# Attention values: one stationary tile with two passes, and the low part of the first column on GpSimd and in passes of its own

## The chip, the cores and the metric

The kernel runs on one core of a Trainium2 chip. The metric is the device time of one execution in microseconds. The same program was run three times before the change; the median counts. One more execution was taken with the hardware profiler, and all rows below come from it.

## The reference

A network of two layers is computed on tokens x of shape (2, 2048, 256): a linear attention, a mixture of 16 experts, a softmax attention and a mixture of 64 experts, each behind a layer norm and each added to x. The change lies in the softmax attention, which has 2 batches with 16 heads of 64 columns and 2048 tokens:

```python
q = rope((h @ w_down_q.T) @ w_up_q.T)          # b, 16 heads, 2048, 64
k = rope((h @ w_down_kv.T) @ w_up_k.T)
v = (h @ w_down_kv.T) @ w_up_v.T
scores = einsum('bhqd,bhkd->bhqk', q, k) / 8
attn = softmax(scores)
out = einsum('bhqk,bhkd->bhqd', attn, v)
out = out @ w_out.T + x
```

Everything is float32. The kernel keeps that precision on TensorE by splitting each operand into a high part, rounded to the matmul's format (fp32r), and a low part, the rest. A product is then the sum of high times high, high times low and low times high.

## The kernel before

`softmax_attention` goes through 32 heads, two (hh = 0, 1) for each of 16 pairs. A head has 4 query blocks (NQB) of 512 queries (QB) and 16 key chunks (KC) of 128 keys. The unit of the loop is a slot: one query block against two key chunks. A block has 8 slots (PER), a head 32 (SLOTS). Each engine runs its own program, in the order in which it is written, and waits for counting semaphores. Slot n costs:

- TensorE, `scores(n)`: for each of two chunks two matmuls, keys against queries (L1792, with the low parts of queries in the other half of the contraction) and a second one (L1793) that also subtracts each query's stabiliser through two extra rows. They fill a buffer of 128x1024 in PSUM, `ps_s`, of which there are two.
- ScalarE, `pair`: two exponentials of that buffer over 1024 columns, `pf` in full float32 (L1740) and `ph` rounded to fp32r (L1741). There are four buffers (NP) of each.
- `low_part`: `pl = pf - ph`, the first 512 columns on VectorE (L1657), the other 512 on GpSimd (L1594).
- TensorE, `values(n)`: for each of the two chunks three matmuls of 512 columns into `ps_v`: vh x ph, vl x ph and vh x pl (L1809 to L1811). vh holds the high part of the values and ones in column 64, so that row 64 of the result is the softmax's denominator; vl holds the low part.
- TensorE, `products(j)`, and VectorE, `maxima(j)`: the same keys against rearranged queries into `ps_u`, and the maximum over them, 13 slots (PAHEAD) ahead, for the stabilisers. After each 8th maximum `stabilisers` (L1644, L1649, L1651) runs three operations on four columns, and SP copies their two rows (`nmh`, `nml`) into the key and query tiles (`rows`, L1497).

TensorE's order within slot n is scores of slot n+2, the first chunk's values, products 13 slots ahead, the second chunk's values. VectorE's order is `low_part(n+1)`, in four slots of a head a `cut_low` (L1625, the high part of the next head's queries and keys), the maximum 13 ahead, and behind the cut a `take_low` (L1632, the low part). In slots 16 to 23 GpSimd also splits the next head's values (`split_values` L1581, `low_values` L1587). ScalarE also copies a finished block's 65 rows out of PSUM (`output`, L1723) in slot 2 of the next block, and gathers the queries of the next head (`gather_queries`, L1732) in slot 6. SP, the queue that issues DMAs, stores that result (`store_o`, L1502 and L1504), loads the next head's tiles and places the low parts.

The scores' wait is what frees a score buffer: `scores(n+2)` waits for ScalarE's rounded exponential of slot n:

```python
if j == 0:
    pe.wait_ge(s["p_ready"], g * SLOTS + (n + 1))
```

Before attention, in the stage `project`, SP's `first_head` loads the first head's tiles, the values among them, into space of a weight tile (`wup`, L1169).

## Time and profile before

| | us |
|---|---|
| median of three runs | 4279.99 |
| lowest and highest of them | 4273.54, 4281.08 |
| the profiled execution | 4285.43 |
| its span on the core | 4283.7 |
| its mean granted TensorE clock | 0.951 of full speed |

In the span TensorE is busy 91% of the time, VectorE 84%, ScalarE 62%, GpSimd 52%. Attention fills the time from 926 to 3783 us; the projection stage lies ahead of it, from about 640 us. Engines are named PE (TensorE matmul), PEld (its weight load), DVE (VectorE), ACT (ScalarE), POOL (GpSimd) and SP (the DMA queue). Matmuls overlap, so the time of one in a row is longer than the distance between two starts; the same holds, by some 0.09 us, for instructions of ScalarE and VectorE that wait for nothing. A row of the windows gives the stretch and its length, and then the busy times of PE, PEld, DVE, ACT and POOL in this order. An idle time in brackets comes with what ended it.

### The profile page before, as it was taken

How to read it: one execution, taken by the hardware profiler on the slowest of the kernel's cores; microseconds unless marked ns; L12 is line 12 of the kernel's file. 1: busy time of each engine (PE TensorE's matmuls, PEld its weight loads, DVE VectorE, ACT ScalarE, POOL GpSimd, SP SyncE). 2: the span in 40 equal slices, each digit the busy share in tenths (PEclk: the TensorE clock that was granted, in tenths of full speed). 3: DMA queues.
4: the chain of work that ended last, by engine and by line, in shares of the span. 5: the costliest groups of instructions: out<-in, count | busy, mean ns of one | idle time of the engine just before them, and what ended most of it. 6: DMA issues, size and time to landing. Idle time of an engine off the chain costs nothing. (4 is left out here: it accounts for less than half of the span.)

```text
span 4283.7 us, 54989 instructions
## 1 busy us (share of the span) xinstructions
PE 3888.7 (91%) x17786; PEld 2966.0 (69%) x17786; DVE 3604.2 (84%) x4517; ACT 2638.7 (62%) x3523; POOL 2219.8 (52%) x1837
## 2 busy tenths in 40 slices
PE   7949978769999999999999999999999999989563
PEld 4635545548888888888888888888888888867321
DVE  7845558769999999999999999999999999946511
ACT  6613334337777777777777777777777777732221
POOL 2547756745555555555555555555555555520163
PEclk9969989979999999999999999999999999989776
DMA  7223446842233222332223322233222232056296
GB/s 265 58 51 63 66 99 237 272 133 56 51 70 66 56 56 50 69 67 56 56 50 66 72 55 59 50 63 74 53 59 51 61 76 52 15 169 211 86 238 166
DMA packets 335314, 388.13 MB, mean 91 GB/s; under 512 B 141516, under 2 KB 263185, under 8 KB 322483
## 3 DMA queue, kind: packets, MB, share of 16 engines
q1 hardware_dynamic: 310966, 358.28, 32.9%
q0 software_dynamic: 24064, 26.32, 3.6%
q8 instruction: 146, 2.39, 0.2%
q14 instruction: 138, 1.13, 0.1%
HBM read 236.66 MB, written 117.79 MB: 83 GB/s over the span
## 5 line engine op out<-in xcount | busy, mean ns | idle before, releaser
L1594 POOL TENSOR_TENSOR at_pl<-at_pf,at_ph 128x512 fp32r<-128x512 f32 x1024 | 1330.9, 1300 | 1325.1 <-ACT at_ph L1741 1324.9
L1740 ACT ACTIVATE at_pf<-at_ps_s 128x1024 f32<-128x1024 f32 x1024 | 1052.0, 1027 | 729.1 <-PE at_ps_s L1793 729.1
L1657 DVE TENSOR_TENSOR at_pl<-at_pf,at_ph 128x512 fp32r<-128x512 f32 x1024 | 1350.7, 1319 | 22.2 <-ACT at_ph L1741 22.2
L1639 DVE TENSOR_REDUCE at_mx<-at_ps_u 128x2 f32<-128x1024 f32 x1016 | 1240.3, 1221 | 13.3 <-PE at_ps_u L1777 10.1
L1741 ACT ACTIVATE at_ph<-at_ps_s 128x1024 fp32r<-128x1024 f32 x1024 | 1045.3, 1021 | 0.0
L1809 PE MATMUL at_ps_v<-at_ph,at_vh 128*128 128x512 f32 x2048 | 811.3, 396 | 0.2 <-POOL at_pl L1594 0.2
L1811 PE MATMUL at_ps_v<-at_pl,at_vh 128*128 128x512 f32 x2048 | 808.8, 395 | 0.0
L1810 PE MATMUL at_ps_v<-at_ph,at_vl 128*128 128x512 f32 x2048 | 807.7, 394 | 0.0
L1809 PEld LDWEIGHTS at_ps_v<-at_ph,at_vh 128*128 128x128 f32 x2048 | 387.5, 189 | 92.1 <-POOL at_pl L1594 0.6
L1810 PEld LDWEIGHTS at_ps_v<-at_ph,at_vl 128*128 128x128 f32 x2048 | 388.2, 190 | 90.8
L1811 PEld LDWEIGHTS at_ps_v<-at_pl,at_vh 128*128 128x128 f32 x2048 | 385.1, 188 | 90.7
L1793 PE MATMUL at_ps_s<-at_q,k 66*128 66x512 f32 x1024 | 408.7, 399 | 0.0
L1793 PE MATMUL at_ps_s<-at_q,at_k 66*128 66x512 f32 x1024 | 408.3, 399 | 0.0
L1792 PE MATMUL at_ps_s<-q,k 128*128 128x512 f32 x1024 | 405.0, 395 | 2.7 <-DVE at_mx L1639 2.4
L1792 PE MATMUL at_ps_s<-at_q,at_k 128*128 128x512 f32 x1024 | 405.4, 396 | 0.0
L1777 PE MATMUL at_ps_u<-k,at_qp 128*128 128x512 f32 x1008 | 317.5, 396 | 33.1 <-DMA at_q<-at_low 31.9
L1777 PE MATMUL at_ps_u<-at_k,at_qp 128*128 128x512 f32 x1024 | 320.5, 394 | 0.0
L1777 PEld LDWEIGHTS at_ps_u<-k,at_qp 128*128 128x128 f32 x1008 | 189.5, 188 | 81.6 <-issue 32.3
L1792 PEld LDWEIGHTS at_ps_s<-q,k 128*128 128x128 f32 x1024 | 195.0, 190 | 47.3 <-DVE at_mx L1639 3.1
L1793 PEld LDWEIGHTS at_ps_s<-at_q,at_k 66*128 66x128 f32 x1024 | 193.4, 189 | 47.0
L1793 PEld LDWEIGHTS at_ps_s<-at_q,k 66*128 66x128 f32 x1024 | 195.0, 190 | 44.0
L1777 PEld LDWEIGHTS at_ps_u<-at_k,at_qp 128*128 128x128 f32 x1024 | 192.2, 188 | 47.2 <-DVE at_mx L1639 0.2
(276 smaller groups left out, 4926.0 us busy)
## 6 DMA issues: line engine op xcount, KB each, us to landing
wgu<-Wgu_in SPq DMA_DIRECT2D x64, 384.0 KB, 6.1
qT<-pj_rot SPq DMA_DIRECT2D x32, 512.0 KB, 5.4
vT<-pj_vo SPq DMA_DIRECT2D x16, 1024.0 KB, 5.8
kT<-pj_rot SPq DMA_DIRECT2D x32, 512.0 KB, 3.2
k<-kT SPq DMA_DIRECT2D x32, 512.0 KB, 9.9
q<-qT SPq DMA_DIRECT2D x32, 512.0 KB, 9.6
at_q<-at_low SPq DMA_DIRECT2D x128, 128.0 KB, 2.3
at_k<-kT SPq DMA_DIRECT2D x32, 512.0 KB, 10.2
```

Source lines behind the costliest of these rows:

```text
L1594: pool.tensor_tensor(pl[:, n % NP, at], pf[:, n % NP, at], ph[:, n % NP, at].bitcast(F32), ALU.subtract).then_inc(s["pl2_ready"], 1)
L1639: dve.tensor_reduce(mx[:, qb % 2, 2 * i:2 * i + 2], maxima_at(base, j)[:, 0:2], X, ALU.max).then_inc(s["u_max"], 1)
L1657: dve.tensor_tensor(pl[:, n % NP, at], pf[:, n % NP, at], ph[:, n % NP, at].bitcast(F32), ALU.subtract)\
L1740: act.activation(pf[:, n % NP], ps_s[:, n % 2], ACT.Exp, scale=DH ** -0.5)
L1741: act.activation(ph[:, n % NP], ps_s[:, n % 2], ACT.Exp, scale=DH ** -0.5)\
L1777: m = pe.matmul(maxima_at(base, j)[:, w], tile, k1[hh][:, kb * QB:(kb + 1) * QB], start=True, stop=True)
L1792: pe.matmul(out, k1[hh][:, ks], q1[hh][:, qs], start=True, stop=False)
L1793: m = pe.matmul(out, k2[hh][0:MROW + 2, ks], q2[hh][0:MROW + 2, qs], start=False, stop=True)
L1809: pe.matmul(out, vh[:, hh, c], ph[:, n % NP, keys], start=c == 0, stop=False)
L1810: pe.matmul(out, vl[:, hh, c], ph[:, n % NP, keys], start=False, stop=False)
L1811: m = pe.matmul(out, vh[:, hh, c], pl[:, n % NP, keys], start=False, stop=c == KC - 1)
```

## The change

**Values.** One stationary tile `va` of 128 columns takes the place of `vh` and `vl`: columns 0 to 63 hold the high part, column 64 ones, columns 65 to 127 the low parts of value columns 1 to 63. A chunk's values are two matmuls, va x ph and va x pl. Rows 0 to 63 of the result then are the high sums, row 64 the denominator, rows 65 to 127 what the low parts of columns 1 to 63 add. One low column, that of value column 0, has no room in the tile.

**Last low column.** Of a block's 16 chunks nine (the odd ones and chunk 14) take it in a third matmul of their own, with the tile `vx` (`own_product`). For the other seven (chunks 0, 2, ..., 12) GpSimd multiplies `ph` with the low value of that column and adds up (`first_sums`): 11 operations of 128x512 a block. ScalarE does the product for chunks 4 and 10 (`scale_first`), behind the exponentials of slots 2 and 5. A matmul with the tile `first` (`fold`) adds the sum over the partitions, in slot 0 of the next block.

**Output.** ScalarE copies all 128 rows (`o_all`) and then rows 64 to 127 with a scale that clears row 64 (`o_lo`), both in slot 2 of the next block. GpSimd adds them (`whole`) in slot 3, and SP stores after that.

**Exponentials and low part.** ScalarE computes `ph` first, waits for its completion, and then writes the full exponential over the scores in PSUM; the tile `pf` is gone. VectorE's `low_part` subtracts all 1024 columns, one input in PSUM and one in SBUF. GpSimd has no part in it, and takes over `take_low` for all heads but the first one (in slots 8, 10, 12 and 14). The scores of slot n+2 now wait for `low_part` of slot n.

**Values' load.** The first head's values are loaded in attention, behind its low parts, and the raw load and the values of the second head come behind `rows(0, 0, 0)`.

```diff
-                self.vf0 = self.wup[:, 2].rearrange("p (k d) -> p k d", d=DH)
-                    sp.dma_start(self.vf0, self.vT[0, :, :, 0:DH]).then_inc(s["head_in"], 16)
-                sp.wait_ge(s["head_in"], 16 * 7)
+                sp.wait_ge(s["head_in"], 16 * 6)
...
+        BY_ACT = (4, 10)
+        SUMS = PER - 1
+        NX = 2 * PER - SUMS
+        TAIL = 3
...
+            def own_product(c):
+
+                if c == KC - 2:
+                    return NX - 1
+                return c // 2 if c % 2 == 1 else None
+
+            def sums_before(n):
+
+                return n // PER * SUMS + sum(own_product(c) is None for c in range(2 * (n % PER)))
...
                 def store_o(pr, hh, qb):
-                    sp.wait_ge(s["o_ready"], pr * (2 * NQB) + (hh * NQB + qb + 3))
+                    sp.wait_ge(s["o_added"], pr * (2 * NQB) + (hh * NQB + qb + 1))
...
                     low_parts(0, 0, i)
+                load_v(0, 0)
+                rows(0, 0, 0)
                 load_raw(0, 1)
                 load_v(0, 1)
-                rows(0, 0, 0)
...
+                    pool.tensor_copy(va[:, hh, at, 0:DH], vf[:, hh, at]).then_inc(s["vh_ready"], 1)
+                    pool.tensor_tensor(va[:, hh, at, DH + 1:], vf[:, hh, at, 1:], va[:, hh, at, 1:DH].bitcast(F32), ALU.subtract)\
...
-                def low_part(g, n):
-                    pool.wait_ge(s["p_ready"], g * SLOTS + (n + 3))
-                    stand_alone(pool, s["turns"])
-                    at = slice(QB, 2 * QB)
-                    pool.tensor_tensor(pl[:, n % NP, at], pf[:, n % NP, at], ph[:, n % NP, at].bitcast(F32),
-                                       ALU.subtract).then_inc(s["pl2_ready"], 1)
+                def first_column(g, hh):
+                    if g > 1:
+                        pool.wait_ge(s["sums"], TAIL + (g - 1) * NQB * SUMS)
+                    pool.wait_ge(s["vh_ready"], g * NQB + NQB)
+                    pool.tensor_tensor(vl0[:, hh].unsqueeze(2), vf[:, hh, :, 0:1], va[:, hh, :, 0:1].bitcast(F32), ALU.subtract)\
+                        .then_inc(s["vl0_ready"], 1)
+
+                def own_products(g, hh):
+                    pool.wait_ge(s["vl0_ready"], g + 1)
+                    pool.tensor_copy(vx[:, hh, 0:NX - 1, 0:1], vl0[:, hh, 1::2].unsqueeze(2)).then_inc(s["vx_ready"], 1)
+                    pool.tensor_copy(vx[:, hh, NX - 1:, 0:1], vl0[:, hh, KC - 2:KC - 1].unsqueeze(2)).then_inc(s["vx_ready"], 1)
+
...
+                def first_sums(g, hh, n):
+
+                    qb, c2 = n // PER, n % PER
+                    if n == 0:
+                        pool.wait_ge(s["vl0_ready"], g + 1)
+                    pool.wait_ge(s["p_ready"], g * SLOTS + (n + 1))
+                    for j in range(2):
+                        c = 2 * c2 + j
+                        if own_product(c) is not None:
+                            continue
+                        p = ph[:, n % NP, j * QB:(j + 1) * QB].bitcast(F32)
+                        low0 = vl0[:, hh, c:c + 1].broadcast_to([P, QB])
+                        done = g * NQB * SUMS + sums_before(n) + j
+                        scaled = (g * NQB + qb) * (SUMS - 3) + c // 2 - sum(b < c for b in BY_ACT)
+                        if done > 0:
+                            pool.wait_ge(s["sums"], TAIL + done)
+                        if c == 0:
+                            pool.tensor_tensor(acc[:], p, low0, ALU.mult).then_inc(s["sums"], 1)
+                            continue
+                        if c in BY_ACT:
+                            add = parta[:, BY_ACT.index(c)]
+                            pool.wait_ge(s["scaled_act"], (g * NQB + qb) * 2 + BY_ACT.index(c) + 1)
+                        else:
+                            add = part[:, scaled % 2]
+                            pool.tensor_tensor(add, p, low0, ALU.mult).then_inc(s["scaled"], 1)
+                            pool.wait_ge(s["scaled"], scaled)
+                        if c < KC - 4:
+                            to = acc[:]
+                        else:
+                            if g * NQB + qb > 1:
+                                pool.wait_ge(s["fold_done"], g * NQB + qb - 1)
+                            to = accr[:, qb % 2]
+                        pool.tensor_tensor(to, acc[:], add, ALU.add).then_inc(s["sums"], 1)
+
+                def whole(g, qb):
+
+                    pool.wait_ge(s["o_ready"], 4 + 2 * (g * NQB + qb + 1))
+                    pool.tensor_tensor(o_st[:, qb % 2], o_lo[:, qb % 2], o_all[0:DH, qb % 2], ALU.add).then_inc(s["o_added"], 1)
 
                 def head(pr, hh, prepare):
                     g, nxt = pr * 2 + hh, pr * 2 + (hh + 1)
                     for n in range(SLOTS):
-                        if n + 1 < SLOTS or prepare:
-                            low_part(g, n + 1)
+                        first_sums(g, hh, n)
+                        if n % PER == 3 and g * NQB + n // PER > 0:
+                            whole((g * NQB + n // PER - 1) // NQB, (n // PER - 1) % NQB)
+                        if not prepare:
+                            continue
+                        i = n - 8
+                        if 0 <= i < 2 * NQB and i % 2 == 0:
+                            take_low(nxt, 1 - hh, i // 2)
                         i = n - SLOTS // 2
...
+                        if i == 2 * NQB:
+                            first_column(nxt, 1 - hh)
+                        if i == 2 * NQB + 1:
+                            own_products(nxt, 1 - hh)
...
+                whole(HEADS - 1, NQB - 1)
...
+                    if base > 0:
+                        dve.wait_ge(s["low_ready"], base * NQB + (i - 1))
...
-                    dve.wait_ge(s["p_ready"], g * SLOTS + (n + 3))
-                    at = slice(0, QB)
-                    dve.tensor_tensor(pl[:, n % NP, at], pf[:, n % NP, at], ph[:, n % NP, at].bitcast(F32), ALU.subtract)\
+                    dve.wait_ge(s["p_ready"], g * SLOTS + (n + 1))
+                    dve.wait_ge(s["pf_ready"], g * SLOTS + (n + 1))
+                    if n >= NP or not isinstance(g, int) or g > 0:
+                        dve.wait_ge(s["pv_done"], g * SLOTS + (n + 1))
+                    dve.tensor_tensor(pl[:, n % NP], ps_s[:, n % 2], ph[:, n % NP].bitcast(F32), ALU.subtract)\
                         .then_inc(s["pl_ready"], 1)
-                        if cutting:
-                            take_low(nxt, 1 - hh, i // 2)
...
-                    act.wait_ge(s["pv_done"], g * SLOTS + ((qb + 1) * PER + NP))
+                    act.wait_ge(s["fold_done"], g * NQB + qb + 1)
                     act.wait_ge(s[f"o{qb % 2}_out"], g * 64 + (32 * (qb // 2) + 32))
-                    act.activation(o_st[:, qb % 2], ps_v[0:DH + 1, qb % 2], ACT.Copy).then_inc(s["o_ready"], 1)
+                    act.activation(o_all[:, qb % 2], ps_v[:, qb % 2], ACT.Copy).then_inc(s["o_ready"], 1)
+                    act.activation(o_lo[:, qb % 2], ps_v[DH:P, qb % 2], ACT.Copy, scale=others[DH:P]).then_inc(s["o_ready"], 1)
...
+                def scale_first(g, hh, n):
+
+                    c, b = 2 * (n % PER), BY_ACT.index(2 * (n % PER))
+                    if n < PER:
+                        act.wait_ge(s["vl0_ready"], g + 1)
+                    if g * NQB + n // PER > 0:
+                        act.wait_ge(s["sums"], TAIL + (g * NQB + n // PER - 1) * SUMS + c // 2 + 1)
+                    act.activation(parta[:, b], ph[:, n % NP, 0:QB].bitcast(F32), ACT.Copy, scale=vl0[:, hh, c:c + 1])\
+                        .then_inc(s["scaled_act"], 1)
+
                 def pair(pr, last=False):
                     for n in range(2 * SLOTS):
                         act.wait_ge(s["s_full"], pr * (2 * SLOTS) + (n + 1))
                         act.wait_ge(s["pv_done"], pr * (2 * SLOTS) + (n + 1))
-                        act.activation(pf[:, n % NP], ps_s[:, n % 2], ACT.Exp, scale=DH ** -0.5)
+                        act.wait_ge(s["sums"], TAIL + pr * (2 * NQB * SUMS) + sums_before(n - NP + 1))
                         act.activation(ph[:, n % NP], ps_s[:, n % 2], ACT.Exp, scale=DH ** -0.5)\
                             .then_inc(s["p_ready"], 1)
+                        act.wait_ge(s["p_ready"], pr * (2 * SLOTS) + (n + 1))
+                        act.activation(ps_s[:, n % 2], ps_s[:, n % 2], ACT.Exp, scale=DH ** -0.5)\
+                            .then_inc(s["pf_ready"], 1)
+                        if 2 * (n % PER) in BY_ACT:
+                            scale_first(pr * 2 + n // SLOTS, n // SLOTS, n % SLOTS)
...
-                        pe.wait_ge(s["p_ready"], g * SLOTS + (n + 1))
+                        if g > 0 or n > 1:
+                            pe.wait_ge(s["pl_ready"], g * SLOTS + (n - 1))
...
+                            pe.wait_ge(s["vx_ready"], 2 * (g + 1))
                         if c2 == 0:
-                            pe.wait_ge(s["o_ready"], g * NQB + (qb + 1))
+                            pe.wait_ge(s["o_ready"], 2 * (g * NQB + (qb + 1)))
                         pe.wait_ge(s["pl_ready"], g * SLOTS + (n + 1))
-                    else:
-                        pe.wait_ge(s["pl2_ready"], g * SLOTS + (n + 1))
                     c = 2 * c2 + j
                     out, keys = ps_v[:, qb % 2], slice(j * QB, (j + 1) * QB)
-                    pe.matmul(out, vh[:, hh, c], ph[:, n % NP, keys], start=c == 0, stop=False)
-                    pe.matmul(out, vl[:, hh, c], ph[:, n % NP, keys], start=False, stop=False)
-                    m = pe.matmul(out, vh[:, hh, c], pl[:, n % NP, keys], start=False, stop=c == KC - 1)
+                    pe.matmul(out, va[:, hh, c], ph[:, n % NP, keys], start=c == 0, stop=False)
+                    m = pe.matmul(out, va[:, hh, c], pl[:, n % NP, keys], start=False, stop=False)
+                    if own_product(c) is not None:
+                        m = pe.matmul(out, vx[:, hh, own_product(c)], ph[:, n % NP, keys], start=False, stop=False)
                     if j == 1:
                         m.then_inc(s["pv_done"], 1)
+
+                def fold(block_):
+
+                    pe.wait_ge(s["sums"], TAIL + (block_ + 1) * SUMS)
+                    pe.matmul(ps_v[:, block_ % 2], first[:], accr[:, block_ % 2], start=False, stop=True).then_inc(s["fold_done"], 1)
...
+                        if n % PER == 0 and g * NQB + n // PER > 0:
+                            fold(g * NQB + n // PER - 1)
...
+                fold(HEADS * NQB - 1)
```

## Rows read from the trace of the kernel before

**Rows 1.** The page's first part: busy time, share of the span, instructions.
```profile
PE 3888.7 (91%) x17786; PEld 2966.0 (69%) x17786; DVE 3604.2 (84%) x4517; ACT 2638.7 (62%) x3523; POOL 2219.8 (52%) x1837
```

**Rows 2.** Windows of attention and of one head; busy us (instructions), granted clock, DMA share, GB/s.
```profile
926.00:3783.00 2857.00, 2856.72 (x12250) 2313.15 (x12248) 2806.37 (x2666) 2156.09 (x2296) 1555.49 (x1271) 1.00 0.27 57
...
2000.00:2089.30 89.30, 89.30 (x385) 72.36 (x384) 88.38 (x84) 67.46 (x73) 48.72 (x40) 1.00 0.28 59
```

**Rows 3.** The page's groups: line, tiles, count, busy us, mean ns, idle before.
```profile
L1809 PE MATMUL at_ps_v<-at_ph,at_vh 128*128 128x512 f32 x2048 | 811.3, 396 | 0.2 <-POOL at_pl L1594 0.2
```

**Rows 4.** Timeline of one slot: start us, us, engine, line, [idle before <-releaser].
```profile
2000.43 0.39 PE L1792 MATMUL at_ps_s<-q,k 128*128 128x512 f32 x1
...
2000.88 1.29 POOL L1594 TENSOR_TENSOR at_pl<-at_pf,at_ph 128x512 fp32r<-128x512 f32 x1 [1.50 <-ACT at_ph L1741]
...
2001.08 1.64 DVE L1657 TENSOR_TENSOR at_pl<-at_pf,at_ph 128x512 fp32r<-128x512 f32 x1
...
2001.56 1.03 ACT L1740 ACTIVATE at_pf<-at_ps_s 128x1024 f32<-128x1024 f32 x1 [0.85 <-PE at_ps_s L1793]
...
2002.48 1.02 ACT L1741 ACTIVATE at_ph<-at_ps_s 128x1024 fp32r<-128x1024 f32 x1
...
2002.73 1.23 DVE L1639 TENSOR_REDUCE at_mx<-at_ps_u 128x2 f32<-128x1024 f32 x1
```

**Rows 5.** The line of VectorE's subtraction: ns min/median/max.
```profile
L1657 DVE TENSOR_TENSOR at_pl<-at_pf,at_ph x1024: 675/1641/1717, 923.7 to 3780.0; 128x512 fp32r<-128x512 f32 x171
```

**Rows 6.** Timeline of the stabilisers' operations beside GpSimd's.
```profile
1785.69 1.29 POOL L1594 TENSOR_TENSOR at_pl<-at_pf,at_ph 128x512 fp32r<-128x512 f32 x1 [0.70 <-ACT at_ph L1741]
...
1785.99 0.17 DVE L1644 TENSOR_REDUCE at_mg<-at_mx 128x4 f32<-128x16 f32 x1
...
1786.27 0.74 DVE L1649 TENSOR_SCALAR at_nmh<-at_mg 128x4 fp32r<-128x4 f32 x1
...
1786.95 0.73 POOL L1587 TENSOR_TENSOR at_vl<-wup,at_vh 128x256 fp32r<-128x256 f32 x1
...
1787.05 0.65 DVE L1651 SCALAR_TENSOR_TENSOR at_nml<-at_mg,at_nmh 128x4 fp32r<-128x4 f32 x1
```

**Rows 7.** Timeline before attention: GpSimd waits for its own result.
```profile
893.45 0.95 POOL L1587 TENSOR_TENSOR at_vl<-wup,at_vh 128x256 fp32r<-128x256 f32 x1 [0.18 <-POOL at_vh L1581]
```

**Rows 8.** ScalarE's groups of instructions by line.
```profile
L1723 ACT ACTIVATE at_o_st<-at_ps_v 65x512 f32<-65x512 f32 x128 | 75.9, 593 | 2.9 <-PE at_ps_v L1811 2.9
...
L1732 ACT ACTIVATE at_qp<-q 128x512 fp32r<-128x512 f32 x64 | 71.7, 1124 | 13.0 <-PEq L213 13.0
...
L1026 ACT ACTIVATE ex_xgT<-ex_ps_t 128x256 f32<-128x256 f32 x80 | 30.6, 382 | 40.0 <-PE ex_ps_t L972 40.0
...
L1052 ACT ACTIVATE ex_y<-ex_ps_y,ex_wt 128x256 f32<-128x256 f32 x80 | 37.9, 474 | 174.6 <-issue 152.0 <-PE ex_ps_y L1000 20.3 <-DMA x_odd<-ex_y,ex_ent 1.4
```

**Rows 9.** Projection stage, L1252 (ns min/median/max), then its timeline beside GpSimd's.
```profile
L1252 DVE TENSOR_TENSOR pj_t<-pj_ps_e,pj_rope x128: 1190/1215/1227, 655.9 to 871.8; 128x1024 f32<-128x1024 f32 x128
...
704.08 4.61 DVE L1252 TENSOR_TENSOR pj_t<-pj_ps_e,pj_rope 128x1024 f32<-128x1024 f32 x4
...
704.90 1.29 POOL L1281 TENSOR_TENSOR pj_rot<-pj_t 128x512 f32<-128x512 f32 x1
```

**Rows 10.** Timeline at the end of attention, TensorE after a stall.
```profile
3780.78 0.50 PE L1809 MATMUL at_ps_v<-at_ph,at_vh 128*128 128x512 f32 x1
```

**Rows 11.** The lines of the stabilisers: ns min/median/max.
```profile
L1649 DVE TENSOR_SCALAR at_nmh<-at_mg x128: 170/727/818, 913.5 to 3754.6; 128x4 fp32r<-128x4 f32 x128
...
L1651 DVE SCALAR_TENSOR_TENSOR at_nml<-at_mg,at_nmh x128: 161/164/660, 913.8 to 3755.4; 128x4 fp32r<-128x4 f32 x128
```

**Rows 12.** The line of the cuts: ns min/median/max, first and last start.
```profile
L1625 DVE TENSOR_SCALAR at_cut<-at_raw x64: 412/415/422, 948.5 to 3649.4; 128x512 uint32<-128x512 uint32 x64
```

**Rows 13.** Timeline of SP's queue before attention, then the DMA issues.
```profile
901.03 0.60 SPq L1472 DMA_DIRECT2D at_raw<-qT  x1
...
at_vf<-vT SPq DMA_DIRECT2D x16, 512.0 KB, 8.7
```

62 lines of the change are left out of this document (37 added, 25 removed).

## The prediction

> **What bounds the kernel now.** I read the page's busy line first, then the windows of the attention stage, then single turns of its loop in the timeline. TensorE is busy 91% of the span [rows 1], and 100% of the 2857 us of attention, at a granted clock of 1.00 [rows 2]. A slot, the unit of that loop, works on one query block against two key chunks: two ScalarE exponentials over 128x1024, one subtraction of the low part on VectorE and one on GpSimd, one maximum on VectorE, and 12 matmuls of 512 columns. There are 1024 slots (32 heads of 4 blocks of 8 slots), as the x2048 of one of the value passes says at two a slot [rows 3]; 2857/1024 = 2.79 us a slot, and 2.79/12 = 0.233 us a matmul. In a head of 89.3 us VectorE is busy 88.4, ScalarE 67.5, GpSimd 48.7 [rows 2]. So TensorE alone sets the pace, with VectorE right behind. What makes VectorE long is a lock. In the slot at 2000 us its subtraction of two SBUF tiles takes 1.64 us because a GpSimd subtraction (1.29 us) started 0.20 us earlier: it ends 0.55 us after GpSimd's end, work that alone takes 0.68 [rows 4, 5].
>
> **What each engine has to do afterwards, per block of 8 slots.**
> TensorE: scores 4 and maxima 2 a slot stay, values fall from 6 to 4, plus 9 own products and 1 fold: 8x10+10 = 90 instead of 96 matmuls. 6x0.233 = 1.40 us saved, 20.94 left. A slot is 11 matmuls (2.56), slots 0 and 7 have 12 (2.79).
> ScalarE: 8 pairs of exponentials; the second now waits for the first's end, so a pair occupies 1.02+0.04+0.93 = 1.99 instead of 1.85 (0.93 is the distance between starts in rows 4; 0.04 is taken from VectorE's wait on itself, 1787.01 to 1787.05 in rows 6; 0.18, GpSimd's wait on itself in rows 7, is the other bound). Query gather about 1.02. Output: the first copy 0.59, the second with a scale pointer about 0.69 (a pointer adds 0.09: 474 against 382 ns on the same size); two scalings at 0.69 [rows 8]. In starts: 15.9+1.0+0.5+0.6+1.2 = 19.2.
> GpSimd: 11 operations of 128x512 for the sum (5 products, 6 sums), 1 `whole`, 1 `take_low` per block, at 1.29 each, and the splitting of the values, (48.7-32x1.29)/4 = 1.9 a block. Its wait on its own previous result costs 0.18 [rows 7], and in some 7 of them none can be hidden: 13x1.29+1.9+1.3 = 20.0. It may lag some 7 us (ScalarE overwrites a `ph` buffer 4 slots later), so an average below the block's time costs nothing.
> VectorE: `low_part` is one 128x1024 subtraction with one side in PSUM. The trace has just that shape: 1215 ns, 1.15 from start to start, while GpSimd works next to it [rows 9]. The maximum is 1.23 and, started over like the rest, 1.14 from start to start. 8x2.28 = 18.2; stabilisers 0.60 without waits (0.17, 0.17, 0.16 and gaps) [rows 6, 11]; one `cut_low` 0.34 (0.41 less the overlap). Sum 19.2 plus lock waits; the old `take_low` (1.3) is gone from it.
> By sums alone TensorE would remain the bound.
>
> **The new loop.** Before, a score buffer was free when ScalarE had read it. Now the second exponential stands in it until VectorE has subtracted, and `scores(n+2)` waits for `low_part(n)`. Let t be the start of scores for slot n. ScalarE starts 1.13 later (2000.43 to 2001.56), its first result is there at 2.15, the second at 3.22, VectorE starts at 3.25 and ends at 4.47, TensorE can go on at 4.52. Two slots take 5.12, so the slack is 0.60 and steady slots are TensorE's. Once a block it isn't enough. I walk from t0, the start of slot 0 (scores for slot 2):
> - Behind the exponentials of slot 2 ScalarE has the scaling and both output copies: 3.12+0.60+0.50+0.60 = 4.82. The scores of slot 3 are ready at 2.79+1.13 = 3.92. That is 0.90 late. Before, only one copy of 0.50 stood there.
> - `low_part(3)` can start at 4.82+2.12 = 6.94. VectorE's order is `low_part(3)`, maximum, stabilisers, `low_part(4)`: starts 6.94, 8.08, then 9.22+0.60+w = 9.82+w, end 11.04+w. TensorE needs it for slot 4 at 2.79+3x2.56 = 10.47. It starts at 11.09+w: 0.62+w is lost. Each restart costs 0.1 (0.50 instead of 0.39 [rows 10]).
> - After that slot VectorE is 0.28 ahead of what is needed, and the scaling of slot 5 and the gather of slot 6 (0.4 late) stay inside the slack. So the loss comes once a block.
>
> w is the time that the two small stabiliser operations wait for GpSimd. The trace has both ends: `nmh` takes 170 ns alone and 818 at most, `nml` 161 and 660 [rows 11]. At 1786.27 `nmh` ends with the GpSimd subtraction, and `nml` then waits for the next GpSimd operation, which had already begun (1786.95+0.73 = 1787.68; it ends 1787.70) [rows 6]. After the change GpSimd works some 85 to 90% of the time. From the same start its order is product 6.02 to 7.31, sum 7.49 to 8.78, `whole` to 10.0, product of slot 4 to 11.26; `nmh`, wanted at 9.54, waits for `whole`, and `nml` for the product: w = 1.4. With `take_low` in between (block 1 of a head) it is 1.8, with the value splits 0.95. If GpSimd lags by an unrelated time, `nmh` waits 0.57 in the mean, `nml` 1.2 in about half of the cases: 1.2. Bounds are 0 (GpSimd idle or in its 0.18 us gap) and 2.4 (two whole operations). I take 1.25.
> The Trainium skill (SBUF — State Buffer, "Who interferes with whom") has the shared port pair held by the first comer for its whole instruction, taken by `tensor_scalar` in a two-port mode and by two SBUF inputs, not by one input in SBUF. By it w stays as above; if port time were shared instead, four elements would cost next to nothing, w be 0 and the time 4229. Rows 6 (0.74 against 0.17 us) speak for the rule.
>
> **Cuts.** Four a head, in iterations 7, 9, 11, 13. 410 to 420 ns before, never locked, since the subtraction in front had outwaited GpSimd [rows 12]. The first two fall into free time; the third follows the stabilisers and costs its lock wait, 0.6 in the mean, the fourth 0.3, with restarts about 1.0 a head, 0.25 a block (bounds 0 and 0.6).
>
> **Ends.** At the start the vf load follows the last low part (before, the raw load stood there at 901.03) and lands 8.7 later [rows 13]; the four splits take some 7 us, so they end about 917, ahead of the first values at 926, and are hidden by the first maxima; without that cover each us shows. Memsets are shorter by about 1 us. The raw load now waits on SP behind `rows(0,0,0)`, which comes with the first 8 maxima, some 10 us later, and is needed at the first cut at 948.5 [rows 12]: free. At the end a fold, a second copy and `whole` come on the path: 0.3+0.6+1.5, and the first slots wait for `low_part` (1.2). Sum +3 (bounds 0 and 6).
> `store_o` waits for `whole`, some 5 us later than before, and holds the rows DMA behind it on SP to about t0+11; those rows are wanted at t0+17. Free, with 3 us of cover after a landing of 2.
>
> **The sum.** Per block -1.40+0.62+0.10+0.25+w = -0.43+w; with w = 1.25 +0.82, on 126 full blocks +103, ends +3: +106 us. The profiled execution took 4285.4 (span 4283.7), which gives 4391; the median of the timed runs lies 5.4 lower: **4386**. Own range of this case, w from 0.6 to 2.0: 4304 to 4481.
>
> The Trainium skill (ScalarE: Activation LUTs, "Step-by-step: what each stage is for") says that ScalarE writes PSUM faster than SBUF. No row here has such a write. By it the second exponential, and so `low_part`, would come earlier, by an amount that the page does not give; 0.1 us would take about 13 us off the sum.
>
> **Rivals.**
> 1. Slower by GpSimd instead: if its own waits and VectorE's locks bring its 13 operations from some 1.4 to 1.7 us each, a block is 13x1.7+1.9 = 24.0 us, 1.7 above the 22.3 of now: 126x1.7 = +214, 4497. It decides once GpSimd needs more than 22.7 a block. Against: its operations of this size take 1.29 to 1.30 us in each row [rows 4, 6, 9]. 0.08.
> 2. Faster, loop with little lock: GpSimd has lag or gaps such that w is 0.0 to 0.35 and the cuts are hidden. Per block -0.68+w, -0.5 in the mean: 126x0.5 = -63+3, 4220; `nml` had a median of 164 ns before, but with GpSimd half idle. 0.22.
> 3. Faster, TensorE sets the pace all through: -1.40x126+3 = -173, 4107. For it: all other sums are below 20.94. Against: the 0.90 us of ScalarE and the single 0.60 of slack. 0.08.
> 4. Gains and waits cancel (w about 0.4): 4280. 0.07.
> 5. That VectorE's 1024-element subtraction locks with GpSimd, so that the change doesn't unlock anything: VectorE would need more than 1.3 us more a slot. Rows 9 exclude it; below 0.01.
>
> **Chances.** This case 0.55. A measurement of this kernel tells about 0.2% (9 us) from no change. Slower is this case less its low tail of 0.03, and rival 1: 0.60. Same is rival 4 and most of that tail, 0.09; faster rivals 2 and 3 and the rest, 0.31. The range leaves out rival 3, the upper half of rival 1 and the top of this case: 4170 to 4480.
>
> **What would show it.** In the trace after: 90 matmuls a block; no idle of TensorE in slots 1 to 2 and 6 to 7, and a gap in front of the scores for slot 6 of each block (start of slot 4), released by VectorE's `low_part`; `nmh` and `nml` with means well above 0.6 and 0.3 us, together 1.3 to 2; `low_part` near 1215 ns; GpSimd's 128x512 operations at 1.29; heads of about 92 us. Wrong, if the stabilisers stay short (then rival 2), if TensorE shows no idle (rival 3), or if ScalarE or TensorE wait for GpSimd's sums (rival 1).

## The result and the profile after

The changed kernel takes 4391.83 us in the median (4391.32 to 4392.69, four runs), the kernel before 4277.13 (4273.54 to 4281.08, four runs, the three of before and one more): 1.0268 times as long, 95% interval 1.0256 to 1.028. The forecast was 4386. The profiled execution has a span of 4390.9 us, 107.2 more than before's 4283.7. One of the ten executions of e5 below took 17475 us, and its ratio leaves that one out.

The page's busy line, then the windows of the attention and of one head (the columns of [rows 2]):

```profile
PE 3800.1 (87%) x17018; PEld 2790.6 (64%) x17018; DVE 3455.5 (79%) x4393; ACT 2988.0 (68%) x3907; POOL 2765.2 (63%) x2572
```
```profile
926.00:3895.00 2969.00, 2755.71 (x11444) 2130.05 (x11442) 2651.05 (x2534) 2499.17 (x2672) 2096.11 (x1993) 1.00 0.26 55
2000.00:2092.00 92.00, 85.58 (x353) 66.55 (x352) 81.95 (x80) 77.74 (x84) 64.16 (x62) 0.98 0.28 58
```

TensorE has 768 matmuls fewer (six in each of 128 blocks), and no engine is full now: in the attention TensorE was busy for the whole window [rows 2], now for 2755.7 of 2969 us. Where it idles stands in the page's groups (columns of [rows 3]; the last number is the idle time before the group):

```profile
L1746 DVE TENSOR_TENSOR at_pl<-at_ps_s,at_ph 128x1024 fp32r<-128x1024 f32 x1024 | 1246.9, 1218 | 188.9 <-ACT at_ps_s L1842 169.4
L1839 ACT ACTIVATE at_ph<-at_ps_s 128x1024 fp32r<-128x1024 f32 x1024 | 1050.3, 1026 | 455.3 <-PE at_ps_s L1897 449.3
L1842 ACT ACTIVATE at_ps_s<-at_ps_s 128x1024 f32<-128x1024 f32 x1024 | 1032.2, 1008 | 32.5
L1896 PE MATMUL at_ps_s<-q,k 128*128 128x512 f32 x1024 | 421.3, 411 | 105.4 <-DVE at_pl L1746 103.3
L1663 POOL TENSOR_TENSOR at_acc<-at_acc,at_part 128x512 f32<-128x512 f32 x384 | 493.2, 1284 | 30.1
L1896 PE MATMUL at_ps_s<-at_q,at_k 128*128 128x512 f32 x1024 | 420.4, 411 | 101.9 <-DVE at_pl L1746 101.9
L1915 PE MATMUL at_ps_v<-at_ph,at_vx 128*128 128x512 f32 x1152 | 455.8, 396 | 0.0
```

The scores wait for VectorE's low part: 105.4 + 101.9 = 207.3 us, 1.62 a block. The value passes (0.9 us in all) and own products wait for next to nothing. The low part takes 1218 ns, as the projection's shape had it [rows 9]; VectorE's half of it took 1641 in the median with GpSimd's half beside it [rows 5]. The lines of the two stabilisers, `nmh` and `nml`, which answer to [rows 11], and of the cuts, to [rows 12] (ns min/median/max):

```profile
L1736 DVE TENSOR_SCALAR at_nmh<-at_mg x128: 170/733/1197, 902.5 to 3856.0; 128x4 fp32r<-128x4 f32 x128
L1738 DVE SCALAR_TENSOR_TENSOR at_nml<-at_mg,at_nmh x128: 161/165/958, 902.7 to 3856.6; 128x4 fp32r<-128x4 f32 x128
L1712 DVE TENSOR_SCALAR at_cut<-at_raw x64: 417/663/1020, 937.1 to 3747.8; 128x512 uint32<-128x512 uint32 x64
```

One block in the timeline. Its first scores start at 2008.39 (the t0 of the prediction). First ScalarE, then VectorE with GpSimd, then TensorE with the matmul before each of its two stops and the second one behind it (start us, us; in brackets idle before and releaser):

```profile
2009.51 1.03 ACT L1839 ACTIVATE at_ph<-at_ps_s 128x1024 fp32r<-128x1024 f32 x1 [0.71 <-PE at_ps_s L1897]
2010.57 1.01 ACT L1842 ACTIVATE at_ps_s<-at_ps_s 128x1024 f32<-128x1024 f32 x1
2011.49 0.71 ACT L1831 ACTIVATE at_parta<-at_ph,at_vl 128x512 f32<-128x512 f32 x1
2012.11 0.59 ACT L1810 ACTIVATE at_o_all<-at_ps_v 128x512 f32<-128x512 f32 x1
2012.72 0.69 ACT L1811 ACTIVATE at_o_lo<-at_ps_v,at_others 64x512 f32<-64x512 f32 x1
2013.43 1.03 ACT L1839 ACTIVATE at_ph<-at_ps_s 128x1024 fp32r<-128x1024 f32 x1
```
```profile
2015.59 1.23 DVE L1746 TENSOR_TENSOR at_pl<-at_ps_s,at_ph 128x1024 fp32r<-128x1024 f32 x1 [1.13 <-ACT at_ps_s L1842]
2016.73 1.22 DVE L1726 TENSOR_REDUCE at_mx<-at_ps_u 128x2 f32<-128x1024 f32 x1
2017.98 0.17 DVE L1731 TENSOR_REDUCE at_mg<-at_mx 128x4 f32<-128x16 f32 x1
2018.26 0.96 DVE L1736 TENSOR_SCALAR at_nmh<-at_mg 128x4 fp32r<-128x4 f32 x1
2019.24 0.16 DVE L1738 SCALAR_TENSOR_TENSOR at_nml<-at_mg,at_nmh 128x4 fp32r<-128x4 f32 x1
2019.35 1.22 DVE L1746 TENSOR_TENSOR at_pl<-at_ps_s,at_ph 128x1024 fp32r<-128x1024 f32 x1
...
2018.14 1.04 POOL L1655 TENSOR_TENSOR at_part<-at_ph,at_vl 128x512 f32<-128x512 f32 x1
```
```profile
2016.05 0.39 PE L1915 MATMUL at_ps_v<-at_ph,at_vx 128*128 128x512 f32 x1
2016.87 0.50 PE L1896 MATMUL at_ps_s<-at_q,at_k 128*128 128x512 f32 x1 [0.43 <-DVE at_pl L1746]
2017.21 0.40 PE L1897 MATMUL at_ps_s<-at_q,at_k 66*128 66x512 f32 x1
...
2019.31 0.39 PE L1915 MATMUL at_ps_v<-at_ph,at_vx 128*128 128x512 f32 x1
2020.63 0.50 PE L1896 MATMUL at_ps_s<-at_q,at_k 128*128 128x512 f32 x1 [0.93 <-DVE at_pl L1746]
2020.97 0.39 PE L1897 MATMUL at_ps_s<-at_q,at_k 66*128 66x512 f32 x1
```

ScalarE's three extra operations put the next slot's exponential at 2013.43 and VectorE idles 1.13 us for it. Then `nmh`, four elements wide, takes 0.96 us and ends at 2019.22, 0.04 after GpSimd's product (2018.14 + 1.04). The second low part is late by both, and TensorE stops twice in this block, at the starts of slots 3 and 4. A stop costs more than its idle time: between starts the first takes 0.82 us (2016.05 to 2016.87) and the next matmul 0.34, where the usual distance is 0.233, so 0.69 is lost for 0.43 of idle time; the second loses 1.19 for 0.93.

This holds for the whole attention. Over 123 blocks of the trace, from the third on, TensorE idles at the start of slot 3 (0.42 us in the mean) and of slot 4 (1.17) in every block, and elsewhere 0.02.

In the block shown only `nmh` waits, as in blocks 3 and 0 of every head. In block 1 `nmh` waits for `whole` and `nml` for the product behind it (VectorE, then GpSimd); in block 2 both wait too, `nmh` for a split of the values:

```profile
1971.11 0.69 DVE L1736 TENSOR_SCALAR at_nmh<-at_mg 128x4 fp32r<-128x4 f32 x1
1971.83 0.96 DVE L1738 SCALAR_TENSOR_TENSOR at_nml<-at_mg,at_nmh 128x4 fp32r<-128x4 f32 x1
...
1970.48 1.28 POOL L1668 TENSOR_TENSOR at_o_st<-at_o_lo,at_o_all 64x512 f32<-64x512 f32 x1
1971.73 1.03 POOL L1655 TENSOR_TENSOR at_part<-at_ph,at_vl 128x512 f32<-128x512 f32 x1
```

### The profile page after: what moved, and what is told of

It is laid out like the page before. It is cut to its first block and busy times, and to the rows that moved or that the text cites. A ratio compares the mean times of both kernels' runs of the same rounds, so it can differ in the third digit from the quotient of the medians.

```text
span 4390.9 us, 55531 instructions
## 1 busy us (share of the span) xinstructions
PE 3800.1 (87%) x17018; PEld 2790.6 (64%) x17018; DVE 3455.5 (79%) x4393; ACT 2988.0 (68%) x3907; POOL 2765.2 (63%) x2572
## 3 DMA queue, kind: packets, MB, share of 16 engines
q14 instruction: 153, 1.25, 0.1%
## 5 line engine op out<-in xcount | busy, mean ns | idle before, releaser
L1746 DVE TENSOR_TENSOR at_pl<-at_ps_s,at_ph 128x1024 fp32r<-128x1024 f32 x1024 | 1246.9, 1218 | 188.9 <-ACT at_ps_s L1842 169.4
L1839 ACT ACTIVATE at_ph<-at_ps_s 128x1024 fp32r<-128x1024 f32 x1024 | 1050.3, 1026 | 455.3 <-PE at_ps_s L1897 449.3
L1726 DVE TENSOR_REDUCE at_mx<-at_ps_u 128x2 f32<-128x1024 f32 x1016 | 1238.6, 1219 | 110.7 <-PE at_ps_u L1880 100.9
L1842 ACT ACTIVATE at_ps_s<-at_ps_s 128x1024 f32<-128x1024 f32 x1024 | 1032.2, 1008 | 32.5
L1912 PE MATMUL at_ps_v<-at_ph,at_va 128*128 128x512 f32 x2048 | 808.5, 395 | 0.9 <-DVE at_pl L1746 0.9
L1913 PE MATMUL at_ps_v<-at_pl,at_va 128*128 128x512 f32 x2048 | 805.6, 393 | 0.0
L1655 POOL TENSOR_TENSOR at_part<-at_ph,at_vl 128x512 f32<-128x512 f32 x512 | 532.0, 1039 | 249.3 <-ACT at_ph L1839 244.4
L1896 PE MATMUL at_ps_s<-q,k 128*128 128x512 f32 x1024 | 421.3, 411 | 105.4 <-DVE at_pl L1746 103.3
L1663 POOL TENSOR_TENSOR at_acc<-at_acc,at_part 128x512 f32<-128x512 f32 x384 | 493.2, 1284 | 30.1
L1896 PE MATMUL at_ps_s<-at_q,at_k 128*128 128x512 f32 x1024 | 420.4, 411 | 101.9 <-DVE at_pl L1746 101.9
L1663 POOL TENSOR_TENSOR at_acc<-at_acc,at_parta 128x512 f32<-128x512 f32 x256 | 330.7, 1292 | 235.7 <-ACT at_parta L1831 235.7
L1915 PE MATMUL at_ps_v<-at_ph,at_vx 128*128 128x512 f32 x1152 | 455.8, 396 | 0.0
L1913 PEld LDWEIGHTS at_ps_v<-at_pl,at_va 128*128 128x128 f32 x2048 | 388.7, 190 | 92.0
L1912 PEld LDWEIGHTS at_ps_v<-at_ph,at_va 128*128 128x128 f32 x2048 | 388.9, 190 | 89.4 <-DVE at_pl L1746 1.8
```

The costliest lines, as they stand in the source:

```text
L1655: pool.tensor_tensor(add, p, low0, ALU.mult).then_inc(s["scaled"], 1)
L1663: pool.tensor_tensor(to, acc[:], add, ALU.add).then_inc(s["sums"], 1)
L1726: dve.tensor_reduce(mx[:, qb % 2, 2 * i:2 * i + 2], maxima_at(base, j)[:, 0:2], X, ALU.max).then_inc(s["u_max"], 1)
L1746: dve.tensor_tensor(pl[:, n % NP], ps_s[:, n % 2], ph[:, n % NP].bitcast(F32), ALU.subtract)\
L1839: act.activation(ph[:, n % NP], ps_s[:, n % 2], ACT.Exp, scale=DH ** -0.5)\
L1842: act.activation(ps_s[:, n % 2], ps_s[:, n % 2], ACT.Exp, scale=DH ** -0.5)\
```

## The experiments

Twelve kernels, each timed in three rounds beside the kernel before. "Block" is measured alike in all: from the first to the last start of the low part, divided by the 1023 slots between, times 8. TensorE's own work for 90 matmuls is 20.94 us, for 96 22.34.

| kernel | median us | ratio to before (95%) | block us |
|---|---|---|---|
| before | 4274 to 4280 | 1 | 22.34 |
| the change | 4391.8 | 1.0268 (1.0256 to 1.028) | 23.24 |
| e1 tiny sums | 4243.8 | 0.9924 (0.9906 to 0.9942) | 22.05 |
| e2 stabilisers on GpSimd | 4230.4 | 0.989 (0.9873 to 0.9906) | 21.95 |
| e3 copies spread | 4236.8 | 0.9901 (0.9884 to 0.9918) | 22.03 |
| e4 both | 4177.1 | 0.976 (0.9744 to 0.9776) | 21.57 |
| e5 before, load moved | 4275.6 | 0.9991 (0.9981 to 1.0) | 22.33 |
| e6 e4, one scaling | 4198.5 | 0.9812 (0.9795 to 0.9828) | 21.74 |
| e7 all products own | 4273.6 | 0.9985 (0.9975 to 0.9994) | 22.29 |
| e8 tiny sums, exp to SBUF | 4295.5 | 1.0039 (1.0026 to 1.0051) | 22.45 |
| e9 exp to SBUF | 4690.8 | 1.0977 (1.0959 to 1.0996) | 25.54 |
| e11 e4, scaling in slot 1 | 4166.6 | 0.9748 (0.9732 to 0.9765) | 21.50 |
| e12 e4, ten own products | 4206.2 | 0.9841 (0.9824 to 0.9857) | 21.81 |
| e13 e1 and e3 | 4146.0 | 0.9695 (0.9679 to 0.9711) | 21.29 |

The kernels did not all run beside the same before: its median was 4279.8 for e1 to e4, 4279.9 for e5 to e8 and 4274.1 for e9 to e13. Differences of 10 us across these groups are read from the ratios.

The same length for each of a head's four blocks, from the starts of the scores over the same 123 blocks. GpSimd has `take_low` in block 1 and splits the next head's values in block 2; three of VectorE's four cuts stand in block 1:

| kernel | block 0 | block 1 | block 2 | block 3 |
|---|---|---|---|---|
| before | 22.37 | 22.38 | 22.37 | 22.36 |
| the change | 22.83 | 24.07 | 23.30 | 22.83 |
| e1 | 22.05 | 22.09 | 22.07 | 22.04 |
| e2 | 21.77 | 22.51 | 21.82 | 21.78 |
| e4 | 21.91 | 21.76 | 21.37 | 21.34 |
| e6 | 23.18 | 21.68 | 21.12 | 21.08 |
| e12 | 22.98 | 21.94 | 21.24 | 21.18 |
| e13 | 21.31 | 21.28 | 21.31 | 21.30 |

**e1: the sums on 16 of 512 columns.**
```diff
+W = 16
...
-p = ph[:, n % NP, j * QB:(j + 1) * QB].bitcast(F32)
+p = ph[:, n % NP, j * QB:j * QB + W].bitcast(F32)
...
-pool.tensor_tensor(to, acc[:], add, ALU.add).then_inc(s["sums"], 1)
+pool.tensor_tensor(to, acc[:, 0:W], add, ALU.add).then_inc(s["sums"], 1)
```


> The changed kernel, but GpSimd's 11 operations a block for the sum work on 16 columns instead of 512 (so the low part of value column 0 is left out for most queries). Theory (score buffer held by low_part, ScalarE's output copies in slot 2, and the lock w between the stabilisers and GpSimd): w and the cuts' waits go, the 0.62 + 0.2 us behind the copies stays: block 23.2 -> about 21.9 us, time about 4228 us, TensorE still idle in front of the scores at the start of slots 3 and 4. Rival, GpSimd's throughput holds the loop up: the sums come at once, nothing else waits, block 20.94, about 4105 us. Rival, only the score buffer loop matters and the lock nothing: no change, 4392.

4243.8, near the theory and 139 us from its rivals. Every wait, semaphore and instruction is still there, only GpSimd's operations for the sums are short, and the stabilisers are back at their bare time:
```profile
L1740 DVE TENSOR_SCALAR at_nmh<-at_mg x128: 169/170/173, 904.0 to 3706.4; 128x4 fp32r<-128x4 f32 x128
L1742 DVE SCALAR_TENSOR_TENSOR at_nml<-at_mg,at_nmh x128: 161/164/166, 904.2 to 3706.6; 128x4 fp32r<-128x4 f32 x128
```

**e2: the two stabiliser operations in GpSimd's own queue, the sums whole.**
```diff
-dve.tensor_scalar(nmh[:, qb], mg[:], -1.0, None, ALU.mult).then_inc(s["own"], 1)
...
+pool.tensor_scalar(nmg[:], mg[:], -1.0, None, ALU.mult).then_inc(s["own"], 1)
+pool.tensor_scalar(nmh[:, qb], mg[:], -1.0, None, ALU.mult).then_inc(s["own"], 1)
...
+pool.tensor_tensor(nml[:, qb], nmg[:], nmh[:, qb].bitcast(F32), ALU.subtract).then_inc(s["nm_ready"], 1)
```


> The changed kernel, but the two small stabiliser operations (nmh, nml) move from VectorE to GpSimd (three small ones there, after the sums of slot 3, in front of whole), so VectorE's low_part(4) follows the small maximum at once. Theory: low_part(4) ends at t0+10.9 instead of 12.2, block 23.2 -> about 21.9, time about 4228 us. Rival, GpSimd's throughput: it has 0.6 us more to do a block, 4392 + 126x0.6 = about 4465 us. Rival, lock without weight: 4392.

4230.4. GpSimd keeps all its work and gets three operations more, and the kernel gains 161 us against the change. With e1 this shows that it is the wait of two four-element operations, not GpSimd's throughput. The block falls by 23.24 - 21.95 = 1.29. That is not w alone, since the bare time of the two operations (170 and 164 ns and the gaps behind them) left VectorE's queue too, while the cuts still wait (834 ns in the mean). So it is luck that 21.95 is near what the prediction's sum gives for w = 0, 22.34 - 0.43 = 21.91.

**e3: the copies in slots 3 and 4 instead of both in slot 2, `whole` in slot 5; SP issues the stabilisers' rows ahead of the store of the result.**
```diff
-if n % PER == 2 and n > PER:
-    output(pr * 2 + (n - PER) // SLOTS, (n - PER) % SLOTS // PER)
...
+if n % PER in (3, 4):
+    copy = output if n % PER == 3 else output_low
+    if n > PER:
+        copy(pr * 2 + (n - PER) // SLOTS, (n - PER) % SLOTS // PER)
...
```


> The changed kernel, but ScalarE's two output copies stand behind the exponentials of slots 3 and 4 instead of both in slot 2, GpSimd's whole in slot 5, and SP issues the rows DMA ahead of the store. Theory: low_part(3) is no longer late (0.9 to 1.1 us), low_part(4) is late by w only: block 23.2 -> about 22.2, time about 4265 us (4200 to 4330, since w depends on what GpSimd does at that moment and whole has moved). Rival, GpSimd's throughput: no change, 4392. Rival, the lock alone (copies hidden anyway): no change, 4392.

4236.8, 28 us below the 4265 expected, inside its range. The stop at the start of slot 3 is gone, that of slot 4 is 0.75 us in the mean. The waits of the stabilisers have moved to the second operation:
```profile
L1736 DVE TENSOR_SCALAR at_nmh<-at_mg x128: 169/170/1196, 904.4 to 3704.4; 128x4 fp32r<-128x4 f32 x128
L1738 DVE SCALAR_TENSOR_TENSOR at_nml<-at_mg,at_nmh x128: 161/1022/1310, 904.6 to 3704.6; 128x4 fp32r<-128x4 f32 x128
```
In the mean the two take 338 and 784 ns, 0.79 above their bare time, where they were 1.02 above it in the changed kernel. They still cost: e13 below takes all of these waits away and is 0.74 a block shorter (22.03 to 21.29), where e1 took 1.19 from the changed kernel. Of the 1.21 a block gained here 0.76 is then the copies' own share (e1 to e13), and in the other 0.45 the waits fall into slack.

**e4: both mends.**


> The changed kernel with both: stabilisers' small operations on GpSimd and copies in slots 3 and 4. Theory: only the cuts' waits are left, block 21.2, time about 4140 us, faster than the kernel before (4277). Rival, GpSimd's throughput: slower than 4392. Rival, a second loop (ScalarE with its 19.2 to 20 us a block) takes over: block about 21.8, 4215 us.

4177.1, above the theory's 4140 and below the second loop's 4215. Alone the mends take 161 and 155 us off, together 215, 101 less than their sum. Both stops are gone. Idle time stands now at the start of slot 7 (0.22 a block in the mean, none in block 1 of a head) and, in block 1 alone, in front of the products of slot 4 (0.34), which wait for VectorE's maximum behind a cut. So the cuts' waits are only a part of what is left, and the theory was incomplete.

**e5: the kernel before with the values' load moved.**


> The kernel before with one part of the change alone: the values' first load is moved out of the stage before the attention to its start (four low parts, values, rows, then the second raw load). Theory: the load costs nothing, since in the changed kernel it had landed and been split 16 us before the first values, so the time is 4277 to 4280 us, the kernel before's own; and the attention begins about 1 us earlier or not at all. Rival: the 9 us by which the changed kernel's projection and attention start earlier come from taking this transfer away from the loads of the stage before: then 4268 to 4272. Third: in this kernel GpSimd also has a low part in front of the first values, and the load delays the start: 4285 or more.

4275.6, 0.9991: between 0 and 8 us faster (interval), a little below the 4277 to 4280 of the theory and above its first rival's 4268 to 4272, and the block is before's own. The load costs nothing. In this profile too the projection starts early (its first `pj_t` at 647.6, against 655.9 in [rows 9]).

**e7: all sixteen products on TensorE, no sums.**
```diff
-if c == KC - 2:
-    return NX - 1
-return c // 2 if c % 2 == 1 else None
+return c
```


> The changed kernel with all sixteen chunks' products of the last low column made by TensorE: 96 matmuls a block as in the kernel before, no sums on GpSimd, no scaling on ScalarE, no fold; GpSimd has only the values, the whole result and one cut. Theory (buffer loop plus GpSimd's lock): no lock on the stabilisers, ScalarE has only the two copies extra, the score buffer is still held until the low part is taken; TensorE 22.34 us a block and stalls of 0.1 to 0.2 leave 22.4 to 22.6 a block: 4290 to 4320, faster than the changed kernel's 4392 although it makes six more matmuls a block. Rival, that the score buffer's loop costs by itself whatever is late: the stall of 0.9 us a block stays on top of 22.34, 23.2 a block, 4390. Rival, TensorE's count decides: 4380 or more, since 0.77 x 6 matmuls are added to a loop without slack.

4273.6, a little below the theory's range. The attention window shows TensorE full again, but for its last 12 us, where the attention is over:
```profile
926.00:3783.00 2857.00, 2843.22 (x12238) 2302.19 (x12236) 2514.65 (x2539) 2355.74 (x2422) 467.77 (x562) 1.00 0.28 58
```
The score buffer is held just as long as in the changed kernel, the wait of `scores` for `low_part` is the same, and six more matmuls a block are made: 118 us less. So neither the longer hold of the buffer nor the second copy stops TensorE by itself. This is shown for slots of 2.79 us only: by the prediction's 4.52 two of them leave a slack of 1.06, where the changed kernel has 0.60. The scalings of ScalarE are gone here too.

**e8: e1 with the second exponential in SBUF.**
```diff
-act.activation(ps_s[:, n % 2], ps_s[:, n % 2], ACT.Exp, scale=DH ** -0.5)
+if n > 1 or not isinstance(pr, int) or pr > 0:
+    act.wait_ge(s["pl_ready"], pr * (2 * SLOTS) + (n - 1))
+act.activation(pf[:, n % 2], ps_s[:, n % 2], ACT.Exp, scale=DH ** -0.5)
...
-pe.wait_ge(s["pl_ready"], g * SLOTS + (n - 1))
+pe.wait_ge(s["pf_ready"], g * SLOTS + (n - 1))
```


> The changed kernel with GpSimd's sums on 16 of 512 columns (as in the run with tiny sums, 4244 us) and the second exp written to a buffer in SBUF instead of its own scores in PSUM, so that the next scores wait for that exp and not for VectorE's low part. It leaves out most columns of the sums. Theory: what the tiny sums still lose to TensorE's own 20.94 us a block (22.06) is the score buffer held through the low part while ScalarE's two copies and the scaling in slot 2 put it late; with the buffer free 1.2 us earlier a slot the block is TensorE's own, 20.95 to 21.2: 4105 to 4135. Rival: the loss is VectorE's late low part of its own (the values wait for it as well), then 21.6 or more: 4185 or more. Rival: ScalarE is as long (20.6 of 21 us), 21.3 to 21.6: 4145 to 4185.

A miss: 4295.5, slower than e1 by 52 us. Freeing the score buffer early gained nothing. TensorE no longer waits in front of the scores; it waits a few matmuls later, in the same slots 3 and 4, for VectorE's maximum, which stands behind the late low part, and a little for the low part itself (waiter, releaser, us in all, times, longest):
```profile
PE at_ps_u L1887 <- DVE at_mx L1731: 77.0, 191, 0.6
PE at_ps_v L1919 <- DVE at_pl L1751: 6.8, 30, 0.2
```
So the rival held that has VectorE late of its own. And the low part, with two operands in SBUF now, met GpSimd's full-width operations, `whole` in every block and `take_low` in block 1 (VectorE, then GpSimd):
```profile
2028.49 1.98 DVE L1751 TENSOR_TENSOR at_pl<-at_pf,at_ph 128x1024 fp32r<-128x1024 f32 x1 [1.07 <-issue]
...
2028.08 1.29 POOL L1673 TENSOR_TENSOR at_o_st<-at_o_lo,at_o_all 64x512 f32<-64x512 f32 x1
2029.39 1.15 POOL L1660 TENSOR_TENSOR at_part<-at_ph,at_vl 128x16 f32<-128x16 f32 x1
```
1.98 instead of 1.22 us; and GpSimd's 16 columns, 0.22 us elsewhere, end at 2030.54, 0.07 after the low part. The mean low part is 1307 ns against 1219 in e1: 0.7 us a block, more than the 0.4 by which the block grew (22.36, 22.88, 22.38 and 22.37 by the head's blocks, most in block 1).

**e9: the same with the sums whole.**


> The changed kernel with its full sums and the second exp written to a buffer of two in SBUF instead of its own scores in PSUM (the sums' last buffer is single, to make room), so that VectorE's low part reads two operands from SBUF, and the score buffer is free 1.2 us earlier. Theory (from the run with tiny sums and this buffer, where the low part took up to 1.98 us beside GpSimd's one full-width addition a block, and a 16-column product of GpSimd 1.15 us beside a low part): each low part now waits for a GpSimd operation of 1.0 to 1.3 us and the other way round, VectorE's work a slot grows from 2.44 by 0.6 to 1.3 and becomes the bound: 24.5 to 30 us a block, 4550 to 5250. Rival, that only four-element operations lose to GpSimd: the freed buffer gains the stall in the scores, 22.6 to 22.9 a block, 4310 to 4350. Rival, that nothing changes: 4392.

4690.8, inside the theory's range, 300 us over the change. VectorE is the bound (85.75 of 88 us busy), the low part's mean 1604 ns, and GpSimd's products, 1039 ns in the changed kernel, take 1569:
```profile
2007.47 2.28 DVE L1747 TENSOR_TENSOR at_pl<-at_pf,at_ph 128x1024 fp32r<-128x1024 f32 x1
...
2005.22 2.09 POOL L1656 TENSOR_TENSOR at_part<-at_ph,at_vl 128x512 f32<-128x512 f32 x1
2007.38 1.28 POOL L1664 TENSOR_TENSOR at_acc<-at_acc,at_part 128x512 f32<-128x512 f32 x1
```
So the part of the change that put the second exponential in PSUM is worth about 300 us beside these sums. The edit also makes the sums' last buffer single, to have room; what that costs was not run apart.

**e6, e11, e12: what is left in e4.**
```diff
-BY_ACT = (4, 10)
+BY_ACT = (4,)       # e6; e11 has (2, 10)
...
-SUMS = PER - 1
+SUMS = PER - 2      # e12, with BY_ACT = (4,): chunk 12 has its own product too
```


> The kernel with both mends (stabilisers on GpSimd, copies of the result in slots 3 and 4, 4177 us) and the scaling of slot 5 given back to GpSimd, so that ScalarE scales in slot 2 alone: ScalarE 0.62 less and GpSimd 1.04 more a block. Theory: what is left of the loss is ScalarE running back to back from slot 2 to slot 7, so the block falls from 21.58 to about 21.2 us, times 128 is 50 us less: 4125 to 4150. Rival: GpSimd's chain of sums is then what ends last (about 19.2 of 21.6 us busy, more with its waits) or its queue delays the stabilisers: 4177 or more. Rival: the cut of VectorE is the rest: no change, 4172 to 4180.

> The kernel with both mends (4177 us), ScalarE's first scaling moved from slot 2 (chunk 4) to slot 1 (chunk 2). Theory: what is left of the loss is ScalarE back to back from slot 2 to slot 7; one of its five extra instructions goes to a slot in which it waits, so the stalls shrink: 21.58 to 21.3 a block, 4140 to 4160. Rival, GpSimd's order: its chain now waits for the scaling in slot 1 and the stabilisers in slot 3 come later: 4177 or more. Rival: the loss is elsewhere (cuts): 4173 to 4181.

> The kernel with both mends (4177 us) with ten products of their own instead of nine and six chunks summed instead of seven, one of them scaled by ScalarE instead of two: TensorE 0.233 more a block (21.17), ScalarE 0.72 less, GpSimd 1.29 less. Theory (ScalarE's run of slots 2 to 7 and GpSimd's chain share the 0.64 us a block that is left over TensorE's 20.94): the rest falls to 0.1 to 0.3, 21.3 to 21.5 a block, 4140 to 4165. Rival, that the rest is the score buffer's or VectorE's own and stays: 21.8 a block, 4205. Rival, TensorE alone: 21.17, 4125.

e6 4198.5 and e12 4206.2 came out slower than e4, against the theory. e11's 4166.6 is 10 below e4, less than expected, and about half of that lies in the before beside it; the intervals of the two ratios overlap. By blocks of the head the theory held for e6 and e12 in blocks 2 and 3, which fall by 0.13 to 0.26, and their idle time in slot 7 is gone there; e12's 21.24 and 21.18 are TensorE's own time for 91 matmuls (21.17). The loss is nearly all in block 0, 1.27 and 1.07 longer. ScalarE in a block 0 of e12:
```profile
2059.91 1.01 ACT L1856 ACTIVATE at_ps_s<-at_ps_s 128x1024 f32<-128x1024 f32 x1
2063.00 1.12 ACT L1834 ACTIVATE at_qp<-q 128x512 fp32r<-128x512 f32 x1 [2.08 <-DMA k<-kT]
```
and behind it VectorE and TensorE:
```profile
2066.16 1.22 DVE L1758 TENSOR_TENSOR at_pl<-at_ps_s,at_ph 128x1024 fp32r<-128x1024 f32 x1 [2.60 <-ACT at_ps_s L1856]
```
```profile
2067.44 0.50 PE L1913 MATMUL at_ps_s<-at_q,at_k 128*128 128x512 f32 x1 [0.94 <-DVE at_pl L1758]
```
The gather of the next head's queries waits for their load. My spread moved `whole` to slot 5; SP's store waits for it, and the next head's loads stand behind that store: in e4 the first of them is issued at 2036.12, 6.2 us after the rows of its block (2029.92); in the changed kernel at 2020.73, 1.2 us after them (2019.50), since there the store goes ahead of the rows. Between 1000 and 3700 us the gather waits 14.3 us for these loads in e4 (8.4 + 5.9), 13.7 in e11, 66.4 in e6, 59.2 in e12, and not at all in the changed kernel. By size that covers what e6 and e12 lose to e4 (21 and 29 us). e12 came out at its rival's number, 4205, and not by its rival's mechanism.

Why these two wait longer is in their traces. Both give the product of chunk 10 from ScalarE to GpSimd, which makes it in slot 5, ahead of `whole`, here at 2038.28:
```profile
2038.28 1.04 POOL L1656 TENSOR_TENSOR at_part<-at_ph,at_vl 128x512 f32<-128x512 f32 x1
2039.39 1.30 POOL L1664 TENSOR_TENSOR at_accr<-at_acc,at_part 128x512 fp32r<-128x512 f32 x1
2040.65 1.29 POOL L1679 TENSOR_TENSOR at_o_st<-at_o_lo,at_o_all 64x512 f32<-64x512 f32 x1
```
From the rows to the first load pass 7.24 us in e6 and e12 and 6.20 and 6.19 in e4 and e11, in the mean of 29 heads. ScalarE, with a scaling less, is ready for the gather 17.7 and 17.8 us after that load's issue and not 19.4; and the gather starts 19.8 to 19.9 us after it in all four. A version with the loads ahead of the store wasn't tried.

**e13: tiny sums and copies spread.**


> The changed kernel with GpSimd's sums on 16 of 512 columns (4244 us alone) and the copies of the result spread over slots 3 and 4, the whole result in slot 5; the stabilisers stay on VectorE. It leaves out most columns of the sums. Theory: with no full-width partner for the stabilisers and ScalarE's copies spread, what is left is ScalarE's remaining run, as in the kernel with both mends: 21.3 to 21.6 a block, 4140 to 4180. Rival, that GpSimd's chain makes up that kernel's rest: 21.0 to 21.1 a block, 4105 to 4120. Rival, that the spread adds nothing once no lock is there: 4235 to 4250.

4146.0, inside the theory's range. Of the 1.11 us a block by which e1 misses TensorE's 20.94, the spread takes 0.76 without any lock: that is the copies' share. e4, with full sums and the stabilisers on GpSimd, is 31 us longer than e13 (28 by the ratios), and by blocks of the head nearly all of it lies in block 0 (0.60), where e4's gather waits for the loads and e13's hardly does (0.6 us in all), and in block 1 (0.48), where its cuts wait. In e13 0.35 a block stays, evenly in all four blocks and with 0.02 of idle time. A matmul lasts 0.39 and the next starts after 0.233, so a delay up to 0.16 doesn't show as idle; the weight loads of its scores wait 101.5 us in all for the low part. That ScalarE's remaining run makes it, as the theory has it, isn't shown.

## Why the prediction was right, and where only its sum was

**The place and the mechanism.** TensorE stops for `scores`, released by `low_part`, once ScalarE's slot 2 and the stabilisers have made that late, and nowhere else. Heads take 93.0 us in the mean (4 x 23.24), about 92 were forecast. e1, e2 and e3 show both causes.

**One stop overlooked.** The forecast has one gap a block, at the start of slot 4; there is one at the start of slot 3 too, in every block. The prediction's own walk contains it: `low_part(3)` ends at 6.94 + 1.22 = 8.16, and slot 3 starts at 2.79 + 2x2.56 = 7.91. It moves no later time of the walk, but it costs a second restart.

**The sum: two errors that cancel.** Over TensorE's own 20.94 the block was forecast 0.62 + 0.10 for ScalarE and the restart, 1.25 for w and 0.25 for the cuts, 2.22 in all; it is 2.30 (23.24). e1, in which no stabiliser and no cut waits, splits this: 1.11 stay (22.05) and 1.19 go. So ScalarE's part was 0.39 too low and the two locks together 0.31 too high. That the total came out within 0.08 is luck.

**ScalarE's 0.90 late.** The next exponential starts 5.04 after t0, not 4.82: the starts of scaling and copies are 0.62, 0.61 and 0.71 apart and not 0.60, 0.50, 0.60. The estimates were right for the instructions (718 and 686 ns against 0.69) and too low for their distance. That is 0.22 of the 0.39, and the second restart about 0.10. The block shown is 22.86 long (next t0 at 2031.25), 1.92 over TensorE's 20.94, and the two stops lose 0.69 + 1.19 of it; 0.62 + 1.25 + 0.10 = 1.97 was forecast for a block without a cut.

**w.** 1.25 forecast. In the rows the two operations have means of 808 and 550 ns, 1.02 above their bare 170 and 164. The times agree. In blocks 0 and 3 of a head `nmh` alone waits, about 0.77, and they are 0.78 and 0.79 longer than in e1; in block 2 both wait, 1.24 in sum, and it is 1.23 longer. The order that was walked, `nmh` behind `whole` and `nml` behind the product, is that of block 1 (1.30); in block 2 a split of the values takes the place of `whole`. The prediction took 1.4 for a plain block, 1.8 for block 1 and 0.95 for one with the splits, so its mean is nearer than its cases.

**Cuts.** 0.25 a block forecast. The median rose from 415 to 663 ns. Block 1 of a head, with the last three of its four cuts, is 1.98 longer than in e1, 1.30 of which is w: 0.68 a head, 0.17 a block. In e2, where only the cuts wait, block 1 is 0.7 longer than the others, which gives the same.

**The block and the ends.** +0.82 a block was forecast, 0.90 measured (22.34 to 23.24). From the first scores to the last store the attention took 2864.0 before and 2982.8 after: +118.8, where +106 was forecast with the ends. It also began at 908.57 instead of 919.63, 11.1 earlier, where the ends' sum had about 1 for the memsets. Of that, 8.7 is already there at the first L1252 of the projection [rows 9], which the change does not touch (after it stands at 647.2), and 1.3 is a shorter projection. The same instruction starts between 643.8 and 652.5 in the traces of the experiments, so several us are scatter between executions. Whether before's 655.9, the latest of all, is more than scatter isn't shown: every kernel of the experiments has the load moved, e5 too, but before issues it only at 803.67, 148 us after this instruction, so the load cannot be what makes it late. Between the medians the change costs 114.7 us (4391.8 against 4277.1), where 106 was forecast.

**GpSimd.** Its products take 1039 ns, not 1.29 us (sums 1284, `whole` 1281). The casts of the values take 398 ns where they took 859 beside VectorE's subtraction of two SBUF tiles; that this was the old lock, seen from the other side, is a reading of these two numbers. In the attention GpSimd is busy 2096 of 2969 us, 16.4 a block, less than the 20.0 of the forecast, so rival 1 (more than 22.7) was far off. Neither ScalarE nor TensorE waits for its sums.

**The second exponential** takes 1008 ns in PSUM against 1026 in e8 and e9, where only its destination is SBUF. The Trainium skill (ScalarE: Activation LUTs, "Step-by-step: what each stage is for") has the direction; the size, 18 ns a slot, was too small to matter.

**The lock's rule.** The Trainium skill (SBUF — State Buffer, "Who interferes with whom") lets a VectorE operation with two inputs in SBUF wait for a GpSimd one that reads SBUF, and one with at most one such input never, outside the two-port modes that a `tensor_scalar` such as `nmh` can enter. The changed kernel (1218 ns in 1024 of them, at most 1227) against e9 (1604 in the mean) agrees, with the same subtraction on the same numbers, and so does `nmh`, up to 1197 ns beside the full sums and at most 173 beside e1's short ones.

## What to carry to other kernels

Moving bulk work to GpSimd puts a price on small VectorE operations of the kinds of `nmh` (`tensor_scalar`) and `nml` (two inputs in SBUF): four elements can cost 1.2 us. Look which of them stands on the chain that sets the pace, and either give it to GpSimd's own queue or see that the chain has slack there: here the change lost 115 us, and either cure alone gave back more than that (161 and 155), both together 215. When an output step moves to a later slot, or work is put ahead of it, follow the queue behind its store: here the next loads stood behind it. And look at each block of a head by itself: in e6 and e12 a gain in two blocks lay under a loss in one.

## What the runs showed of the hardware

- The wait goes both ways: a 16-column GpSimd product of 0.22 us took 1.15 beside VectorE's 1024-column subtraction of two SBUF tiles and ended 0.07 after it, and that subtraction took up to 1.98 with GpSimd's addition beside it (e8), up to 2.35 in e9.
- With one operand in PSUM the same subtraction never took over 1227 ns in the changed kernel, with GpSimd busy 64.16 of 92 us.
- A short VectorE operation ends with the GpSimd operation that it meets: `nmh` at 2019.22, the product at 2019.18; `nml` at 1972.79, the product at 1972.76. A second short one waits again for the next.
- A GpSimd product with a broadcast column as second operand takes 1039 ns, an addition of two tiles of the same 128x512 1284.
- In the head from 2000 us TensorE's granted clock is 0.98 of its higher level (2.4 GHz) where it idles 6.42 us of 92 (the change) or 11.05 of 88 (e9), and 1.00 in e7 and e13 without idle and in e12 with 1.73. The first value pass kept its 395 ns (396 before [rows 3]).
